# Attention projection in fours, grouped routing with a matmul swap and a ten-round search, capacity routing in whole arrays

## The diff under test

- Projection: four tiles per step; the squares move to ScalarE, root and reciprocal are done in two halves, and the loops are written out.
- Grouped layer: quarters instead of whole arrays before the sort; the exchange is a matmul with a permutation matrix ahead of the last group of products; the search takes ten rounds of nine candidates, with one fused compare-and-multiply; the scores are no longer divided, the sum over experts is taken by four one-column matmuls per 512 tokens, and its reciprocal multiplies the result at the residual. The transfers of the factors are issued from two queues.
- Capacity layer: the ranks of eight groups come from `max` and `match_replace` in place of all-pairs comparisons; the penalty, the top-8 and the mask work on whole arrays instead of a loop over four tiles; three copies move to ScalarE. The GpSimd loop is written out and the `carry` instructions are gone.

```diff
 def differential_out
-                def norm(i, u, n=None):
...
-                in_pairs(dve, 2, NT, step)
+                def norm(g):
+                    wait_past(dve, turned, g - 1)
+                    dve.tensor_tensor(On[:, g % 2, :]..., tiles_of(Oall, g)..., inv[:, g, :]..., ALU.mult).then_inc(normed, 1)
+                for g in range(2, FOUR):
+                    residual(g - 2)
+                    norm(g)
+                    measure(g - 2)
+                for g in range(FOUR):
+                    act.activation(sq[:, g, :], tiles_of(Oall, g), ACT.Square).then_inc(squared, 1)
...
+                    for j in range(4):
+                        last = pe.matmul(psY[:, g % 2, P * j:P * j + P], OT[:, g % 2, P * j:P * j + P], Wo[:, :], start=True, stop=True)
 def grouped_ffn
-                    for hf in range(2):
-                        sp.dma_start(B[EXP2 * hf:EXP2 * hf + EXP2, :], A[EXP2 * (1 - hf):EXP2 * (1 - hf) + EXP2, :]).then_inc(swap_in, 16)
+                    pe.wait_ge(swapped, 1)
+                    for b in range(4):
+                        wait_past(pe, swap_taken, b - 1)
+                        pe.matmul(psW[:, b % 2, :], mats[:, SWAP, :], quarter(A, b), start=True, stop=True).then_inc(swap_in, 1)
                     multiply_group(GROUPS2 - 1, 0)
...
-                        c.link(dve.tensor_scalar(flag[:, :], psC[:, 0:TRIED], float(BUDGET), -1.0, ALU.is_ge, ALU.mult))
-                        c.link(dve.tensor_tensor(flag[:, :], flag[:, :], more[:, :], ALU.bitwise_and))
-                        dve.tensor_scalar(more[:, :], more[:, :], STEP, None, ALU.logical_shift_right)
-                        c.link(dve.tensor_reduce(bit[:, :], flag[:, :], AX.X, ALU.max))
-                        c.link(dve.tensor_tensor(cur[:, :], cur[:, :], bit[:, :], ALU.bitwise_or))
+                        chain.link(dve.scalar_tensor_tensor(won[:, :], psC[:, 0:TRIED], float(BUDGET), cand[:, :].bitcast(F32), ALU.is_ge, ALU.mult))
+                        chain.link(dve.tensor_reduce(cur[:, :].bitcast(F32), won[:, :], AX.X, ALU.max))
...
-                    dve.tensor_tensor(V[:, :], V[:, :], A[:, :], ALU.mult).then_inc(kept, 1)
-                    dve.wait_ge(summed, 1)
-                    chain.link(dve.tensor_scalar(A[:, :], psV[:, :, :].rearrange("p a b -> p (a b)"), 1e-6, None, ALU.add))
-                    chain.link(dve.reciprocal(A[:, :], A[:, :]))
                     chain.link(dve.tensor_tensor(V[:, :], V[:, :], A[:, :], ALU.mult))
...
                     def down(q, s, g):
                         if s == 0:
                             pe.wait_ge(staged, g + 1)
+                            wait_past(pe, r_ready, g)
+                            for j in range(4):
+                                last = pe.matmul(psN[:, j:j + 1], fst[:, j * P:j * P + P], one[:, :], start=True, stop=True)
+                            last.then_inc(r_summed, 1)
...
+                                last = dve.scalar_tensor_tensor(tile, psY[:, j, :], r[:, j:j + 1], tile, ALU.mult, ALU.add)
 def capacity_ffn
-                    with dve.Fori(0, NT // 4) as k:
...
+                    chain.link(dve.tensor_tensor(st[:, :, :]..., by_group, pen[:, :, :]..., ALU.add))
+                    for n in range(NT):
+                        last = dve.max(t8[:, n, :], st[:, n, :])
...
-                    def carry(k, e):
-                        wait_past(pool, carried[k], e)
-                        pool.tensor_tensor(spare[:, k:k + 1], nought[:, :], nought[:, :], ALU.add).then_inc(carried[k], 1)
...
-                    run(pool, [(3, gather_rows), (-1, add)])
+                    for e in range(-3, EXP3 + 1):
+                        if e + 3 < EXP3:
+                            gather_rows(e + 3, (e + 3) % 8, (e + 3) // 8)
+                        if e > 0:
+                            add(e - 1, (e - 1) % 8, (e - 1) // 8)
```

More of the change, by code:

```diff
@@ L815, in _, with residual, measure @@
+                def residual(g):
+                    dve.wait_ge(y_ready, g + 1)
+                    dve.tensor_tensor(tiles_of(m.X, g), tiles_of(m.X, g), psY[:, g % 2, :], ALU.add).then_inc(x_added, 1)
+                def measure(g):
+                    dve.wait_ge(x_added, g + 1)
+                    for n in range(4 * g, 4 * g + 4):
+                        dve.bn_stats(m.stats[:, n, :], m.X[:, n, :])
                 dve.wait_ge(loaded, 32)
                 dve.tensor_scalar(Wo[:, :], Wo[:, :], sc[:, 0:1], 1.0 - LAMBDA_INIT, ALU.mult, ALU.mult).then_inc(wo_scaled, 1)
-                dve.wait_ge(rms_ready, 1)
@@ L843, in _ @@
-                residual(NT - 1, 1)
-                measure(NT - 2)
-                measure(NT - 1)
+                for g in range(FOUR):
+                    dve.wait_ge(squared, g + 1)
+                    last = dve.tensor_reduce(ms[:, g, :], sq[:, g, :].rearrange("p (a w) -> p a w", w=DH), AX.X, ALU.add)
+                    if g % (FOUR // 2) == FOUR // 2 - 1:
+                        chain.link(last)
+                        half = HALVES[g // (FOUR // 2)]
+                        dve.tensor_scalar(ms[:, half, :], ms[:, half, :], 1.0 / DH, EPS, ALU.mult, ALU.add).then_inc(ms_ready, 1)
@@ new lines, in _ @@
+                for k, half in enumerate(HALVES):
+                    dve.wait_ge(rms_ready, k + 1)
+                    chain.link(dve.reciprocal(inv[:, half, :], rms[:, half, :]))
+                    if k == 0:
+                        norm(0)
+                        norm(1)
+                for g in range(2, FOUR):
+                    residual(g - 2)
+                    norm(g)
+                    measure(g - 2)
+                for g in (FOUR - 2, FOUR - 1):
+                    residual(g)
+                    measure(g)
@@ L858, in _ @@
+                for k, half in enumerate(HALVES):
+                    act.wait_ge(ms_ready, k + 1)
+                    act.activation(rms[:, half, :], ms[:, half, :], ACT.Sqrt).then_inc(rms_ready, 1)
+                for g in range(FOUR):
+                    act.wait_ge(turned, g + 1)
+                    wait_past(act, y_ready, g - 1)
+                    act.activation(OT[:, g % 2, :], psT[:, g % 2, :], ACT.Copy).then_inc(ot_ready, 1)
             @block.tensor
@@ L860, in _, with turn, project @@
                 pe.wait_ge(wo_scaled, 1)
[L862 to L878, removed]
+                def turn(g):
+                    pe.wait_ge(normed, g + 1)
+                    wait_past(pe, ot_ready, g - 1)
+                    for j in range(4):
+                        last = pe.transpose(psT[:, g % 2, P * j:P * j + P], On[:, g % 2, P * j:P * j + P], m.ident[:, :])
+                    last.then_inc(turned, 1)
+                def project(g):
+                    pe.wait_ge(ot_ready, g + 1)
+                    wait_past(pe, x_added, g - 1)
+                    for j in range(4):
+                        last = pe.matmul(psY[:, g % 2, P * j:P * j + P], OT[:, g % 2, P * j:P * j + P], Wo[:, :], start=True, stop=True)
+                    last.then_inc(y_ready, 1)
+                turn(0)
+                for g in range(1, FOUR):
+                    turn(g)
+                    project(g - 1)
+                project(FOUR - 1)
 def norm_of_stats(dve, chain, stats, width, mean, var_eps, tmp):
@@ L1641, in grouped_ffn @@
             count, cols = sb("count", [P, 4], on=routing), sb("cols", [P, 8], on=routing)
-            cur, bit = (sb(n, [P, 1], I32, on=routing) for n in ("cur", "bit"))
+            cur = sb("cur", [P, 1], I32, on=routing)
+            more = sb("more", [P, ROUNDS, TRIED], I32, on=routing)
             loaded = m.sem("loaded")
@@ L1711, in _ @@
                     take_group(0)
-                    with act.Fori(1, GROUPS2) as turn:
+                    with act.Fori(1, GROUPS2 - 1) as turn:
                         take_group(turn)
+                    act.wait_ge(loaded, 64)
+                    for b in range(4):
+                        act.wait_ge(swap_taken, b + 1)
+                        act.activation(quarter(A, b), quarter(B, b), ACT.Copy, scale=sgn[:, 0:1]).then_inc(signed, 1)
+                    take_group(GROUPS2 - 1)
                 @block.vector
@@ L1755, in _ @@
                     by_group = here[:, :].rearrange("p (c g) -> p c g", g=GROUP)
-                    dve.tensor_reduce(gmin[:, :], by_group, AX.X, ALU.min)
                     chain.link(dve.tensor_reduce(gsum[:, :], by_group, AX.X, ALU.add))
-                    before, LINKS = chain.n, 6
                     full = [P, TRIED, NG]
[L1763 to L1767, removed]
+                    per = NG // 8
@@ L1768, in try_bits @@
+                    for k in range(ROUNDS):
+                        chain.link(dve.tensor_scalar(cand[:, :], more[:, k, :], cur[:, 0:1], None, ALU.bitwise_or))
+                        chain.link(dve.tensor_tensor(reach[:, :, :], gsum[:, :].unsqueeze(1).broadcast_to(full),
```

(63 more changed lines are left out.)

178 lines of the change are left out of this document (75 added, 103 removed).

## The computation

```python
def _L0_xattn_ref(...):            # end of the differential attention
    rms = jnp.sqrt(jnp.mean(out * out, axis=-1, keepdims=True) + EPS)   # per head, 8 wide
    out = out / rms * rms_scale * (1.0 - LAMBDA_INIT)
    return out.transpose(0, 2, 1, 3).reshape(b, s, H * DH) @ W_o

def _grouped_routing_scores(router_scores):          # 4096 x 64, G = 64, K = 16
    order = jnp.argsort(-router_scores, axis=0)      # sort each expert's column
    group_score = sorted_vals.reshape(Tq, G, En).sum(axis=1)
    _, top_flat = jax.lax.top_k(group_score.reshape(-1), Tq * K)
    ...                                              # mask of the tokens in the chosen groups
    fs = jnp.where(mask, router_scores, 0.0)
    return fs / (fs.sum(axis=-1, keepdims=True) + 1e-06)
# layer 2: out = einsum(silu(up) * gate * fs, Wdown) + fs @ bdown

def _L3_ffn_ref(...):                                # E = 64, K = 8, G = 8, TG = 4, CAP = 128
    group_scores = jax.lax.top_k(sfc.reshape(n, G, E // G), 2)[0].sum(-1)
    gidx = jax.lax.top_k(group_scores, TG)[1]        # 4 of 8 groups
    topk_idx = jax.lax.top_k(where(group chosen, sfc, -inf), K)[1]   # 8 of 64 experts
    ...                                              # slots by cumulative count, 128 per expert
    y = silu(buf @ w_gate) * (buf @ w_up) @ w_down   # per expert, scattered back with weights
```

## The kernel as it stood

| what | us |
|---|---|
| median of 3 runs (lowest, highest) | 2344.34 (2340.66, 2345.98) |
| profiled execution: its own time | 2356.74 |
| profiled execution: its span | 2355.0 |
| first projection: squares start, last residual starts | 315.0, 392.9 |
| grouped layer: first search round starts | 1513.79 |
| grouped layer: down products, first and last start | 1610.2, 1817.1 |
| capacity layer: first gather, last scatter-add start | 2103.1, 2323.4 |

### One profiled run, no edit

One profiled execution on the slowest core, in us unless ns is written; L12 is line 12 of the kernel. 1 busy time (PEld: TensorE's weight loads), 2 busy tenths in 40 slices (PEclk: granted clock), 3 DMA queues, 4 the chain that ended last, 5 costly groups with the idle time before them and its releaser, 6 DMA issues. The chain is left out here.

```text
span 2355.0 us, 49069 instructions
## 1 busy us (share of the span) xinstructions
PE 1682.6 (71%) x14850; PEld 1190.1 (51%) x14853; DVE 1580.0 (67%) x3661; ACT 816.1 (35%) x1800; POOL 902.3 (38%) x1185
## 2 busy tenths in 40 slices
PE   3999943312399888995996799626998898158883
PEld 2777732011277655663785344214776677135552
DVE  4999963989767753446687899675555677763332
ACT  2544420334355422322563678400000564012221
POOL 1788810346234243014441000004554342018894
PEclk9999965555599988997998899857999898555555
DMA  3222200000000041111003477206774000214446
GB/s 110 66 65 66 63 2 26 0 0 1 7 1 0 15 153 39 41 37 33 1 0 64 180 304 304 104 0 201 284 286 153 2 0 28 86 42 78 77 78 139
DMA packets 178867, 184.55 MB, mean 78 GB/s; under 512 B 101410, under 2 KB 163682, under 8 KB 171234
## 3 DMA queue, kind: packets, MB, share of 16 engines
q1 hardware_dynamic: 155298, 114.23, 15.7%
q10 hardware_dynamic: 9152, 54.63, 6.4%
q0 software_dynamic: 14336, 14.69, 3.5%
HBM read 107.38 MB, written 72.45 MB: 76 GB/s over the span
## 5 line engine op out<-in xcount | busy, mean ns | idle before, releaser
L1920 POOL TENSOR_TENSOR gr_work<-gr_ring 128x512 f32<-128x512 f32 x96 | 121.7, 1280 | 398.3 <-DVE gr_part L1932 310.7
L748 DVE TENSOR_REDUCE at_mx<-at_psS 128x16 f32<-128x1024 f32 x96 | 117.6, 1225 | 95.3 <-PE at_psS L653 95.3
L711 ACT ACTIVATE at_ET<-at_psT 128x512 f32<-128x512 f32 x192 | 114.6, 597 | 172.0 <-PE at_psT L662 171.4
L617 POOL TENSOR_TENSOR at_KM<-at_K,at_mask 128x512 f32<-128x512 f32 x96 | 100.0, 1042 | 154.6 <-ACT at_Q L698 154.6
L1995 PEld LDWEIGHTS gr_psY<-gr_wd,gr_work 128*128 128x128 f32 x1024 | 132.0, 192 | 38.6 <-DVE gr_work L1955 23.9
L388 POOL TENSOR_TENSOR at_E<-at_Z,at_mx 128x512 f32<-128x512 f32 x128 | 130.9, 1044 | 51.2 <-DVE at_mx L513 51.2
L1995 PE MATMUL gr_psY<-gr_wd,gr_work 128*128 128x128 f32 x1024 | 139.9, 280 | 11.6 <-DVE gr_work L1955 11.6
L662 PE MATMUL at_psT<-kept_ident,at_Z 128*128 128x128 f32 x768 | 127.8, 290 | 9.1 <-DVE at_Z L761 5.0
L1844 PE MATMUL gr_psV<-kept_xT,gr_wu 128*128 (+1 forms) x256 | 126.7, 596 | 2.1 <-ACT gr_V L1698 2.1
L249 ACT ACT_TABLE_LOAD x6 | 7.7, 1283 | 346.6 <-PEq L63 331.0
L675 PE MATMUL at_psO<-at_VZ,at_ET 128*64 128x18 f32 x3072 | 107.0, 212 | 15.4 <-ACT at_ET L711 3.9
(11 more groups left out here) (562 smaller groups left out, 4700.2 us busy)
## 6 DMA issues: line engine op xcount, KB each, us to landing
gr_spill<-gr_ring SPq DMA_DIRECT2D x28, 1792.0 KB, 5.7
gr_ring<-gr_spill ACTq DMA_DIRECT2D x28, 1792.0 KB, 7.0
at_amask<-mask_Bx16xSxS_ff SPq DMA_DIRECT2D x128, 128.0 KB, 2.8
cap_acc<-cap_zero SPq DMA_DIRECT2D x2, 2112.0 KB, 12.5
cap_sums<-cap_acc SPq DMA_DIRECT2D x8, 512.0 KB, 7.3
ex_xs<-ex_zero SPq DMA_DIRECT2D x1, 2496.0 KB, 11.1
ex_row<-ex_xs SPq DMA_DIRECT2D x39, 64.0 KB, 1.8
ex_ys<-ex_out SPq DMA_DIRECT2D x39, 64.0 KB, 1.6
```

Source lines behind the costliest of these rows:

```text
L617: pool.tensor_tensor(KM[:, s, :, :], K[:, s, :].unsqueeze(1).broadcast_to([P, 4, P]), mask4[:, :].unsqueeze(2).broadcast_to([P, 4, P]), AL ...
L711: act.activation(ET[:, 4 * a:4 * a + 4, :].rearrange("p r q -> p (r q)"), psT[:, :], ACT.Exp, scale=QK_SCALE).then_inc(exped, 1)
L748: dve.tensor_reduce(mx[:, :].rearrange("p (g v) -> p g v", v=4), psS[:, :, 0:256].rearrange("p g (v k) -> p g v k", k=SEQ), AX.X, ALU.max) ...
L1920: pool.tensor_tensor(tp[:, s % 4, :], ring[:, s // 4, first, :], ring[:, s // 4, first + 1, :], ALU.mult).then_inc(pooled, 1)
```

## On the chip

Faster: a run takes 4.8% less time than it did.

The changed kernel took 2232.55 us (median of four runs, 2232.26 to 2234.9) against 2345.16 us before (2340.66 to 2346.58): a ratio of 0.952, 95% interval 0.9506 to 0.9534, 112.6 us less. The profiled execution took 2232.57 us, its span is 2230.8 us. The profiled execution of before lay 11.6 us above the median of its runs.

A forecast was written before the change was run, and what follows sets the result against it. The prediction took the first projection as bound by one tile's round trip and the expert loop by GpSimd. Savings of 36 + 33 + 14 + 28 = 111 us gave 2233 us, range 2202 to 2260.

The forecast's parts named there:

- The premise that the savings add: Whole kernel: each touched stage is serial inside its barriers, so savings add: 36 + 33 + 14 + 28 = 111 us.
- Projection: forecast 36: First projection: its 78 us, bound by one tile's round trip, fall to 42 us; 36 us saved.
- in fours, TensorE itself should limit at 0.95 to 1.1 us per tile: First projection's loop: with four tiles per step TensorE becomes the limit, at 0.95 to 1.1 us per tile.
- a side case worth up to 20 us in two stages: Projection and expert loop: if TensorE's clock rises there, up to 20 us more saved.
- Grouped layer: forecast 33: Grouped layer: exchange 6 us, search 9 and division 23 saved, about 5 lost in TensorE's loop; together 33.
- The loop of down products: forecast +5: Grouped layer's products: the one-column matmuls and the split residual cost TensorE's loop about 5 us.
- the way to be slower that the forecast priced at 150 us: Grouped layer: swap wait and one-column matmuls lower the clock through the products, adding about 150 us; slower: chance 0.02.
- Capacity routing: forecast 14: Capacity routing: 10 us from the shortened stretch and 4 from three copies off VectorE; 14 us saved.
- 10 of its 37.6 us: Capacity routing: the stretch from 2025.03 to 2062.68 should shrink by 10 of its 37.6 us.
- Expert loop: forecast 28: Expert loop: GpSimd is the limit at 3.38 us per expert; 0.43 us less for 64 experts saves 28 us.
- two carries of 467 ns mean, partly overlapped, cost about 0.68 us: Expert loop: the two carries, priced by their mean length and partly overlapped, cost about 0.68 us per expert.
- TensorE ... takes over as limit: Expert loop: without the carries TensorE, at clock 0.50, becomes the limit at 2.95 us per expert.

## Review

### Why the total came out as forecast, and three of its terms did not

The kernel fell from 2345.16 to 2232.55 us, 112.6 us, where 111 was forecast. The main cause is three touched stages that each lie alone on the path: the first projection gave 43.9 us, the grouped layer 33.9, the capacity layer 36.0. Each of the four parts that was put back alone cost time, and in its own stage: the projection 43.7 us, the division 15.7, the two one-column GpSimd operations 10.4, the ranks 13.8. The premise that the savings add held. No run tested the exchange, the search or the copies on ScalarE alone. That the total is near its forecast is luck, because errors cancel: the projection gave 8 us more than forecast, the capacity routing 11.6 more, the expert loop 17.5 less.

- **Projection: forecast 36, measured 43.9. The step that failed is "in fours, TensorE itself should limit at 0.95 to 1.1 us per tile".** That is TensorE at half clock, as it ran before. As the tightened loop began, the granted clock went from 0.50 (1.2 GHz) to 1.00 (2.4 GHz): TensorE was busy 2.86 of 4 us at 0.50 just before the rise, where the loop of before had 9.45 of 20 us at 0.50. With the projection of before put back it was again 5.51 of 12 us at 0.50. At 1.00 TensorE needs 0.66 + 1.06 us of a turn of 2.94 us for four tiles, and waits 1.38 us for VectorE's next tiles while VectorE waits 0.86 us for the products. So the round trip is still the limit, at 0.73 us per tile. Another profile of the same projection caught turns at 0.50: 4.21 us, or 1.05 us per tile, as forecast, but with the same wait of 1.38 us, so TensorE alone isn't the limit at that level either. Had the changed kernel's six full turns run at 0.50, they would have taken 6 x 1.27 = 7.6 us more (an estimate from such turns), so the level of the clock is nearly all of what the stage gave beyond its forecast. The prediction had this as a side case worth up to 20 us in two stages; it came true in one.
- **Grouped layer: forecast 33, measured 33.9.** Up to the search's first answer from TensorE it became 9.9 us shorter where 6 was forecast for the exchange by a matmul: 2.9 of it lie ahead of the exchange, 7.0 from there on; other profiles of the changed code give up to 2.3 us less, and no run put the exchange back alone. The 13.65 us wait for the DMA fell to 1.67, but the first search round then waits 6.83 us for TensorE, which still has products to do, as forecast. From that first answer to its end the search fell from 30.7 to 20.7 us (9 forecast), the division's part ahead of the loop by 24.3 us (23 forecast).
- **The loop of down products: forecast +5, measured +8.6, and 1.6 more ahead of it.** Two runs with the same loop kept clock 1.00 through the groups of 512 tokens, took 26.0 to 26.3 us for each but the first, and were 4.1 us over the loop of before: that is the added work, near its forecast. In the changed kernel's profile the last three full groups took 27.5 to 27.9 us, and stretches of 25 us there were at 0.93: 4.5 us more. With the division put back at the scores, which takes the one-column matmuls and the split residual out together, the stretches were at 1.00 and a group took 25.9 us. The dips come and go between runs of the same loop, so their cause stays open; only profiles with the added work show them in these groups. They are in kind the way to be slower that the forecast priced at 150 us for half speed throughout.
- **Capacity routing: forecast 14, measured 25.6.** The step that was mis-sized is "10 of its 37.6 us" for the ranks, and "three copies off VectorE save 4". The stretch from the group scores to the scan fell by 14.4 us, and putting the ranks and their loop back alone cost 13.6 of it: 32 maxima take 2.27 us as one run of instructions, where compares over all pairs of groups took 2.3 us a pass. From the scan over the token lists to their ends it is 5.7 us less; that stayed so with the old ranks, so it isn't theirs, and it is where the copies went to ScalarE, though no run put them back alone. Of the remaining 5.5 us, 2.6 lie between the ends and the first gather, where a memset and the first one-column operation are gone, and 2.9 ahead of the scores. These 2.9 us can't be told from the spread: the same stretch took 33.7 to 39.6 us in the seven profiles of the changed code.
- **Expert loop: forecast 28, measured 10.5. The step that failed is "two carries of 467 ns mean, partly overlapped, cost about 0.68 us".** The records of two carries add to almost 1 us per expert, but the longer one overlaps the end of the scatter-add, and the shorter one ran inside a gap of 0.30 us that GpSimd left between two indirect transfers in the changed kernel too. Each carry widened its gap from 0.30 to 0.38 us: 0.16 us per expert, 10.4 us for 64, which is what the loop lost when the carries alone were put back (220.2 us, and 220.3 before). Writing the loop out gave nothing.
- **The next limit: "TensorE ... takes over as limit" at 2.95 us per expert failed too.** GpSimd is still the limit at 3.19 us per expert (0.99 gather, 1.59 scatter-add, two gaps). With every second scatter-add left out GpSimd had 2 us to spare in each pair, and the expert only fell to 3.11 us, 4.3 us for the whole kernel. Then the ring of four gather buffers binds, by the trace: 54 of 60 gathers start 0.77 to 0.80 us after ScalarE has last read the buffer that they fill. TensorE, busy 92% of this stretch at clock 0.50, takes 2.96 us per expert without its waits for gathers; the forecast's size was right for that, but it is only a part of the ring. No run tried more buffers.

The record of a gather is 0.99 us, but TensorE's first use of its rows comes 2.7 us after the gather's start, and that is part of the ring. The Trainium skill ("DMA: Bandwidth & Descriptors", section "Anatomy of one DMA — SWDGE (gpsimd) path") gives such a transfer a fixed cost of about 2.0 us, most of it the wait until the write is confirmed. The trace agrees in size: 1.7 us pass from the end of the gather's record to the first use; it doesn't split them.

### What to carry to other kernels

Price a small operation between two transfers by the gap between them with and without it, not by its record: here records of 0.20 and 0.78 us were worth 0.08 each. Before an engine at half clock is named as the next limit, work out the stage at both clock levels, since tightening a loop can change the level, and look at the ring of buffers as well as at the busy shares. Check each term of a sum against its stage: this total time was within 1 us of the forecast while three of its terms were off by 8 to 18 us.

### What the runs showed of the hardware that was not expected

- GpSimd left 0.30 us between the record of one indirect transfer and the next where the profile shows no wait; a one-column operation put there made it 0.38.
- Half the rows hardly shortened a scatter-add's record on GpSimd: 1.45 us for 64 rows, 1.59 for 128.
- From the end of ScalarE's weighing to the start of a gather that waits on it took 0.77 to 0.80 us in 54 of 60 cases with every second scatter-add left out. The releaser that the profile names for that wait was another engine, whose result was 2.1 to 4.7 us old.
- TensorE was busy 64.37 of 70 us in the expert loop and stayed at clock 0.50, while it rose to 1.00 in the projection after 2.86 of 4 us. Busy time in the records alone did not tell which level is granted. The same projection code was still at 0.50 from 332 to 336 us in another profile, and the same loop of down products showed stretches below 1.00 in four profiles and none in two others.
